# The mask of equal keys in the message stage: ScalarE's Abs and Relu in place of VectorE's comparison

## The edit

The comparison leaves VectorE's list of phases. ScalarE gets a phase `mask` behind `copy` and ahead of `silu`: four `Abs` of 128x128, one per tile, give the distance |key of the row - spread key|, and one `Relu` of 128x512 gives relu(1 - distance), which is 1 for equal keys and 0 for others, the keys being whole numbers. There is one new buffer, `apart`, and one semaphore between the two steps.

```diff
+            apart, distances = S.sb("apart", [EP, GT, EP]), S.sem("di")
@@ VectorE
-                def mask(g, slot, turn):
-                    await_(dve, row_ready, g + 1)
-                    await_(dve, summed, g - 1)
-                    dve.tensor_tensor(same[slot][:, :, :], keys_row[:, :, 0:EP], over(key[:, g * GT:(g + 1) * GT, 0:1], [EP, GT, EP]),
-                                      ALU.is_equal).then_inc(mask_ready, 1)
-
-                straight(G, [(norm_lag, norm), (mask_lag, mask), (stats_lag, stats), (take_lag, take)])
+                straight(G, [(norm_lag, norm), (stats_lag, stats), (take_lag, take)])
@@ ScalarE
+                def mask(g, slot, turn):
+                    act.wait_ge(row_ready, g + 1)
+                    await_(act, mask_ready, g)
+                    for j in range(GT):
+                        ins = act.activation(apart[:, j, :], keys_row[:, j, 0:EP], ACT.Abs, bias=key[:, g * GT + j, 0:1], scale=-1.0)
+                    ins.then_inc(distances, 1)
+                    act.wait_ge(distances, g + 1)
+                    await_(act, summed, g - 1)
+                    act.activation(same[slot][:, :, :], apart[:, :, :], ACT.Relu, bias=K.ones[:, 0:1], scale=-1.0).then_inc(mask_ready, 1)
+
-                    ph += [(mul_lag, message), (norm_lag, copy), (take_lag, silu)]
+                    ph += [(mul_lag, message), (norm_lag, copy), (mask_lag, mask), (take_lag, silu)]
```

## The computation

```python
hi = h[ei]
hj = h[ej]
x = jnp.concatenate((hi, hj, d2), axis=-1)
msg = jax.nn.silu(x @ mW1 + mb1)
msg = _layer_norm(msg, ln_g, ln_b)
msg = jax.nn.silu(msg @ mW2 + mb2)
agg = jax.ops.segment_sum(msg, ei, num_segments=h.shape[0])
```

## Where the time went without the edit

| what | value |
|---|---|
| time, median of 3 (lowest to highest) | 6028.99 us (6028.9 to 6037.72) |
| the profiled execution: own time / span in the trace | 6023.18 / 6021.5 us |
| granted TensorE clock, whole span / 1000 to 1150 us | 0.828 / 0.95 of full |
| busy in 1000 to 1150 us: PE, DVE, ACT, POOL | 129.8, 125.5, 56.7, 114.6 us |
| gathers in the stage, 784, POOL: busy / idle before them | 778.1 / 238.8 us |
| what VectorE's `take` waited for gathers | 143.0 us, 48 times |
| what TensorE's transposes waited for `norm` | 149.6 us |

### One profiled run, no edit

How to read it: one execution, slowest core, us unless ns; L and a number is a source line. 1 busy time by engine, 2 the same in 40 slices (tenths; PEclk the granted TensorE clock), 3 DMA queues, 4 the chain that set the end, 5 groups by cost and what they waited for, 6 DMA issues and landing times. The chain is left out here.

```text
span 6021.5 us, 75577 instructions
## 1 busy us (share of the span) xinstructions
PE 4180.7 (69%) x25080; PEld 3697.2 (61%) x25080; DVE 3742.7 (62%) x8245; ACT 1624.5 (27%) x2171; POOL 2847.9 (47%) x2722
## 2 busy tenths in 40 slices
PE   0125888888645999965888972475639697688865
PEld 0114666666435888854777762475639697668864
DVE  7875788888514554454888873544578687443434
ACT  2312333333212221211222220112226465112211
POOL 0004777777554777303666544437727384510000
PEclk9556999999866999986888885787869898789877
DMA  9403666666402222115877861004212121002100
GB/s 134 5 12 125 185 190 194 191 189 191 143 15 68 62 55 65 37 44 158 246 240 237 249 202 51 16 28 117 83 46 78 55 75 51 15 6 78 53 15 23
DMA packets 545811, 606.41 MB, mean 101 GB/s; under 512 B 257002, under 2 KB 457862, under 8 KB 544199
## 3 DMA queue, kind: packets, MB, share of 16 engines
q1 hardware_dynamic: 401653, 339.79, 21.0%
q0 software_dynamic: 143808, 262.13, 15.4%
HBM read 408.65 MB, written 212.51 MB: 103 GB/s over the span
## 5 line engine op out<-in xcount | busy, mean ns | idle before, releaser
L653 POOL DMA_INDIRECT dense<-copies,cell x784 | 893.0, 1139 | 531.8 <-POOLq L100 279.5
L991 POOL DMA_INDIRECT t_trec<-natural,edge x392 | 395.0, 1008 | 153.7 <-issue 119.2
L1459 POOL DMA_INDIRECT m_got<-mB,idx x392 | 391.1, 998 | 119.5 <-issue 119.5
L1459 POOL DMA_INDIRECT m_got<-mA,idx x392 | 387.0, 987 | 119.3 <-issue 119.3
L1613 PE MATMUL m_prod<-m_W,m_xT 128*128 128x256 f32 x1568 | 394.4, 395 | 0.0
L2330 POOL DMA_INDIRECT a_got<-aKV,idx x256 | 276.7, 1081 | 157.1 <-DVE H L2554 88.1
L1613 PEld LDWEIGHTS m_prod<-m_W,m_xT 128*128 128x128 f32 x1568 | 283.9, 191 | 79.3 <-issue 48.1
L1972 PE MATMUL t_hp<-t_T,t_w1l 128*128 128x320 f32 x1280 | 290.7, 314 | 27.4 <-DVE t_c2b L1905 25.3
L1889 DVE CAST t_hidl<-t_hid 128x640 fp32r<-128x640 f32 x160 | 85.0, 531 | 340.7 <-ACT t_hid L2020 338.6
L2020 ACT ACTIVATE t_hid<-t_hp,t_c 128x640 f32<-128x640 f32 x160 | 127.3, 796 | 546.0 <-PE t_hp L1972 546.0
L1567 ACT ACTIVATE m_act<-m_pre 128x1024 f32<-128x1024 f32 x98 | 103.5, 1056 | 619.0 <-DVE m_pre L1519 619.0
(11 more groups left out here) (800 smaller groups left out, 13904.9 us busy)
## 6 DMA issues: line engine op xcount, KB each, us to landing
sums<-a_out SPq DMA_DIRECT2D x49, 1088.0 KB, 6.6
sums<-m_out SPq DMA_DIRECT2D x98, 512.0 KB, 4.4
dense<-m_blank SPq DMA_DIRECT2D x196, 195.3 KB
s_raw<-in_L_ffn_w SPq DMA_DIRECT2D x16, 1024.0 KB
g1b_count<-dense SPq DMA_DIRECT2D x75, 183.1 KB
g2b_count<-dense SPq DMA_DIRECT2D x75, 183.1 KB
rec<-t_trec POOLq DMA_DIRECT2D x28, 476.0 KB, 6.2
dense<-copies,cell POOLq DMA_INDIRECT x784, 3.3
```

Of the source, the lines that this page charges most:

```text
L653: pool.indirect_dma_start(K.dense[k], bass.IndirectOffsetOnAxis(ap=K.cell[k][:, t:t + 1], axis=0), K.copies[:, t:t + 1], None, bounds_chec ...
L991: pool.indirect_dma_start(self.got[slot][:, j, :], None, self.K.natural, bass.IndirectOffsetOnAxis(ap=self.K.edge[:, t:t + 1], axis=0)).th ...
L1459: pool.indirect_dma_start(got[g % 3][m][:, j, :], None, tables[m], bass.IndirectOffsetOnAxis(ap=idx[:, g * GT + j, c:c + 1], axis=0)).then ...
```

## Timing with the edit

The kernel now needs 3.5% more time.

The changed kernel takes 6248.89 us (median of 4 runs, 6243.69 to 6254.99) against 6033.35 us before (4 runs): a ratio of 1.0347, 95% interval 1.0328 to 1.0367, or 215.5 us slower.

A forecast was written before the change was run, and what follows sets the result against it. The prediction took GpSimd's gathers as the Message stage's pace before, and TensorE's round, lengthened by waiting for the mask, after. It summed 6029 + 80 (hold) + 83 (clock) - 3 to about 6185 us, range 6090 to 6290.

The forecast's parts named there:

- The stage runs at the gathers' pace, so VectorE's saved 0.68 us buys nothing: Message stage: GpSimd's eight gathers set 10.38 us a group, so VectorE's 0.68 us buys nothing in the steady state.
- The spread starts 3.0 us later, for ScalarE's copy, four Abs and a Relu, and TensorE has nothing to fill it; the round becomes 11.2 us, 80 us in all: TensorE's spread of the next keys waits for ScalarE's mask; round 8.2 to 11.2 us, adding 80 us over 98 groups.
- Half of the groups lose 1.7 us to the clock, 83 us in all: TensorE's spread and masked-row sum at half clock cost about 1.7 us more in half the groups, 83 us.
- Less 3 us at the stage's end: At the Message stage's end, VectorE's shorter work saves about 3 us at most.
- The strongest way to the other side: ScalarE's five instructions overlap, TensorE's spread is held only 2.0 us, clock stays up: round 10.2 us, total 6026 us.

## Afterwards

### Why the prediction was right, and where its terms were too small

The main cause of the measured outcome: TensorE spreads the keys of the next group into a single PSUM buffer, and may do so only when the present mask has been made from it. The change has ScalarE make that mask behind the copy of TensorE's own latest transposes. So TensorE stood about 3.00 us in each of 97 rounds (291.1 us in all), and TensorE's round, 8.2 us before and hidden under the gathers' 10.38 us, became the pace of the stage at 12.64 us. With nothing but the mask moved to the head of ScalarE's turn the kernel took 6038.06 us, against 6035.99 us for the kernel before the change and 6248.89 us for the changed one; with a second buffer for the spread keys alone it took 6069.75 us.

- **"The stage runs at the gathers' pace, so VectorE's saved 0.68 us buys nothing": right.** With the mask at the head of ScalarE's turn VectorE has 0.68 us less to do in each group, and the ratio to before is 1.0007. VectorE merely waits longer for gathers, 199.4 us instead of 143.0.
- **"The spread starts 3.0 us later, for ScalarE's copy, four Abs and a Relu, and TensorE has nothing to fill it; the round becomes 11.2 us, 80 us in all": the mechanism was right, the term too small.** The rounds at full clock take 11.45 us, and with the hold filled by matmuls whose result nobody reads the whole kernel took 6140.78 us, 105 us above before. The spread started 4.04 us after the transposes' start, where it had been 0.87 us before (1006.71 to 1007.58): 0.17 us more of a delay than the predicted 3.0. Two prices in it were too low: the four Abs took 1.14 us for 0.9 and the Relu 0.72 us for 0.6. About half of that was made up: the first Abs starts 0.12 us before the copy ends, and the forecast had rounded its own sum up by 0.1 us (from the copy's end, 1008.91 + 0.9 + 0.1 + 0.6 is 1010.5, not 1010.6). Both instructions read their bias from a tile, and the rows that priced them, 277 and 598 ns, were copies without one; no run varied that alone. The Trainium skill, "ScalarE: Activation LUTs", section "What ACT_TABLE_LOAD costs", puts an instruction with such a bias at about 280 ns plus 0.833 ns for each element, and says that each such operand adds about 93 ns. By that, an estimate, an Abs of 128 is 387 ns and a Relu of 512 is 707 ns; the trace agrees, with 383 and 721 ns. Another 0.1 us is the spread itself: with TensorE idle before it, eight matmuls take 1.16 us, and right behind the transposes 1.06 us.
- **"Half of the groups lose 1.7 us to the clock, 83 us in all": the price of one fall was right, the share too small.** Rounds whose sum took 2.6 us or more lasted 13.12 us (median of 67), rounds at full clock 11.45 us (median of 28): 1.67 us apart. But 67 of 98 groups were hit, not half, so that it cost 12.64 - 11.46 = 1.18 us a group. Filling the hold with matmuls left the spread as late as it was, 4.03 us after the transposes' start, and took 108.1 us off.
- **"Less 3 us at the stage's end": wrong.** From the last gather's start to the start of the last sum it was 28.7 us before (1575.7 to 1604.4) and is 65.0 us after (1762.0 to 1827.0): the groups already gathered are worked off at TensorE's slower round. This is inside the 12.64 us and no cost of its own. With the mask at the head of ScalarE's turn, where VectorE has the same relief, it was 27.8 us: 0.9 us saved, not 3.
- **The strongest way to the other side**, a time of 6026 us, asked for a hold of 2.0 us or less and a clock that stays up. The hold was 3.00 us, and the granted clock in the stage 0.90.

The two terms measured 105 and 108 us, 213 us together, where the forecast had 80 and 83, less the 3 at the end. That is 53 of the 64 us by which the time lies above the forecast 6185 us, inside its range of 6090 to 6290; the rest is the forecast's rounding and the kernel before itself, which ran at 6033 to 6036 us beside the later runs, not 6029.

Two tempting readings of the page after are wrong. VectorE's stats wait 387 us for ScalarE's Silu, and ScalarE is 175 us busier; yet with the mask first ScalarE does the same work and the stats' wait is 1.1 us. And with that Silu put ahead of the mask, to serve the stats sooner, the hold grew to 3.94 us and the kernel to 6418.13 us.

### What to carry to other kernels

When an instruction moves to another engine, ask first which queue position it lands in and whose buffer it frees, and only then how long it takes: here the same five instructions cost 213 us behind the copy and 2 us, which is within noise, at the head of the turn. Price a hold of TensorE twice, as time and as clock. And where several engines wait in a ring, move or fill one wait at a time; the longest wait of the stage, 387 us of VectorE, was only an echo.

### What the runs showed of the hardware that was not expected

**Idle time in one piece costs clock, in small pieces it doesn't.** From 600 to 1580 us TensorE was busy 845.8 us in the kernel before and 843.5 us with the mask first, practically the same; the granted clock was 0.93 and 0.99. Before, 43 waits of 2.0 to 5.6 us, after late gathers, stood ahead of the transposes, and most of them, though not all, were followed by slower matmuls. With the mask first six waits above 1 us are left there, up to 6.7 us, and most of the idle time is two short waits in each round:

```profile
1109.18 1.16 PE L1624 MATMUL m_keys<-ident,fk 128*128 128x128 f32 x8 [0.55 <-ACT m_same L1582]
...
1111.01 1.99 PE L1632 MATMUL m_total<-m_V,m_same 128*128 128x256 f32 x8 [0.67 <-ACT m_V L1572]
```

The test of this is the changed kernel with its hold of 3.00 us filled by matmuls: the granted clock over the same stretch rose from 0.90 to 1.00.

The Trainium skill, "TensorE: Matmul & The Clock Gate", section "Why this matters for your kernels", advises against long idle gaps between bursts of matmuls; the trace agrees, as gaps of 3.00 us cost the full clock in 67 of 98 groups, and with gaps of 0.55 and 0.67 us only one sum of 98 took 2.6 us or more.

**A gather that starts while VectorE's add is running ends only about 0.8 us after that add.** The kernel with two key buffers, 675 to 705 us:

```profile
688.62 0.96 POOL L1460 DMA_INDIRECT m_got<-mB,idx  x1 [0.30 <-issue]
689.32 1.23 DVE L1517 TENSOR_TENSOR m_pre<-m_got 128x1024 f32<-128x1024 f32 x1
689.88 1.49 POOL L1460 DMA_INDIRECT m_got<-mA,idx  x1 [0.30 <-issue]
...
701.24 1.22 DVE L1517 TENSOR_TENSOR m_pre<-m_got 128x1024 f32<-128x1024 f32 x1 [3.58 <-DMA m_got<-mB,idx]
701.91 1.38 POOL L1460 DMA_INDIRECT m_got<-mB,idx  x1 [0.30 <-issue]
```

A gather usually takes GpSimd 0.96 us. One that starts 0.56 us into the add takes 1.49 us, one at 0.67 us takes 1.38 us: both end about 2.05 us after the add began. One that started before the add is not delayed, nor is one that started within its first 0.04 us. All 65 gathers of this kernel above 1.3 us, and all 25 of the kernel before, overlap such an add, which reads two tiles in SBUF; the 598 gathers of this kernel that meet no add take at most 1.06 us. Counted over 0.957 us each, the gathers that start within an add lose 40.0 us here and 16.3 us in the kernel before: 23.7 of the 25.8 us by which the gathers are busier. In 48 of the 65 the start lay 0.5 to 0.6 us into the add, in the kernel before in 3 of 25, so the two engines' turns seem to have fallen into an unlucky phase. No run varied this alone, so it is read from traces and not tested. The Trainium skill, "SBUF — State Buffer", section "Who interferes with whom", states that a VectorE instruction with two inputs in SBUF contends with a GpSimd instruction that reads SBUF, and that the one issued first keeps the other out; the trace agrees where the add came first. Where the gather came first it shows no delay within the add: the 90 adds that started during a gather took 1.23 us on average, the other 8 took 1.24 us.
